# One VectorE rescale for queries and keys, in place of one on VectorE and one on GpSimd

## The edit

Queries and keys become the two halves of one buffer `rrkk`. One VectorE instruction per level, with hand-made access patterns, walks over the first-half keys and second-half queries of all blocks (128x1024 elements in all) and multiplies them by the matching halves of `dt`. GpSimd's `rescale_keys` and the semaphore `s_kup` go; level 0 has one VectorE instruction instead of two. GpSimd's other work keeps its order.

```diff
@@ -156,8 +156,8 @@
         tdh = sb("tdh", [P, N // 2])
         ee = sb("ee", [P, HALVES, N])
         dt = sb("dt", [P, 2 * HBS * L])
-        kk = sb("kk", [P, HBS, L])
-        rr = sb("rr", [P, HBS, L])
+        rrkk = sb("rrkk", [P, 2, HBS, L])
+        rr, kk = rrkk[:, 0], rrkk[:, 1]
         vv = sb("vv", [P, HBS, 2, HS])
         gg = sb("gg", [P, HALVES, N])
         rk = ee[:].rearrange("p h (b t) -> p (h b) t", b=B)
...
@@ -385,7 +385,6 @@
                     if n == 6:
                         pe.wait_ge(s_keep, before(step, KEPT) + 1)
                     pe.wait_ge(s_rup, before(step, 7) + n)
-                    pe.wait_ge(s_kup, before(step, 7) + n)
                 if n == 1:
                     pe.wait_ge(s_bon, through(step))
                 if n >= 2 and n - 2 < MASKED:
@@ -447,7 +446,6 @@
 
                 pe.wait_ge(s_keep, through(step, KEPT))
                 pe.wait_ge(s_rup, through(step, 7))
-                pe.wait_ge(s_kup, through(step, 7))
                 if later(step):
                     pe.wait_ge(s_state, before(step))
                 for hb in range(HBS):
@@ -788,7 +786,6 @@
                 act.wait_ge(s_wmm, through(step))
                 if later(step):
                     act.wait_ge(s_state, before(step))
-                    act.wait_ge(s_kup, before(step, 7))
                     act.wait_ge(s_rup, before(step, 7))
                     act.wait_ge(s_dec, before(step))
                 for h in range(HALVES):
@@ -1048,18 +1045,17 @@
                         v.wait_ge(dve_own, dve_did.total())
                 ins.then_inc(s_tree, 1)
 
-            def rescale_queries(step, n):
+            def rescale(step, n):
+
 
                 m = LEVELS[n]
+                pairs = HBS * L // (2 * m)
                 v.wait_ge(s_lev, before(step, 7) + n + 1)
                 if n:
                     v.wait_ge(s_rup, before(step, 7) + n)
-                over = dt[:, DT_AT[m]:DT_AT[m] + HBS * L // m].rearrange("p (n k two) -> p n k two", n=HBS, two=2)[:, :, :, 0]
-                r = rr[:].rearrange("p n (k two m) -> p n k two m", two=2, m=m)[:, :, :, 1, :]
-                if m > 1:
-                    v.tensor_tensor(r, r, bcast(over, m), ALU.mult).then_inc(s_rup, 1)
-                else:
-                    v.tensor_tensor(r[:, :, :, 0], r[:, :, :, 0], over, ALU.mult).then_inc(s_rup, 1)
+                both = bass.AP(rrkk, m, [[2 * HBS * L, P], [HBS * L - m, 2], [2 * m, pairs], [1, m]])
+                over = bass.AP(dt, DT_AT[m], [[2 * HBS * L, P], [1, 2], [2, pairs], [0, m]])
+                v.tensor_tensor(both, both, over, ALU.mult).then_inc(s_rup, 1)
 
             def keep_level(step, n):
 
@@ -1204,36 +1200,33 @@
 
             def levels(step, more=True, tail=True):
                 v.wait_ge(s_tree, through(step))
-                rescale_queries(step, 0)
-                lone = dt[:, DT_AT[1]:DT_AT[1] + HBS * L].rearrange("p (n two) -> p n two", two=2)[:, :, 1]
-                k = kk[:].rearrange("p b (n two) -> p (b n) two", two=2)[:, :, 0]
-                v.tensor_tensor(k, k, lone, ALU.mult).then_inc(s_kup, 1)
+                rescale(step, 0)
                 v.wait_ge(s_bonmm, through(step))
                 if later(step):
                     v.wait_ge(s_vb, before(step))
                 v.tensor_copy(bon[:].rearrange("p b (h q) -> p h b q", q=2), pair[0][:].rearrange("p (h b c) -> p h b c", h=HALVES, b=B)[:, :, :, 0:2]).then_inc(s_bon, 1)
                 keep_level(step, 0)
-                rescale_queries(step, 1)
+                rescale(step, 1)
                 keep_level(step, 1)
                 ffn_product(step, 0)
                 ffn_scale(step, 0)
-                rescale_queries(step, 2)
+                rescale(step, 2)
                 ffn_round(step, 0)
                 keep_level(step, 2)
                 ffn_product(step, 1)
-                rescale_queries(step, 3)
+                rescale(step, 3)
                 ffn_scale(step, 1)
                 keep_level(step, 3)
                 ffn_product(step, 2)
-                rescale_queries(step, 4)
+                rescale(step, 4)
                 ffn_round(step, 1)
                 if more:
                     head_stats(step + 1)
                 ffn_product(step, 3)
-                rescale_queries(step, 5)
+                rescale(step, 5)
                 if tail:
                     add_down(step - 1, 3)
-                rescale_queries(step, 6)
+                rescale(step, 6)
                 ffn_scale(step, 2)
                 ffn_scale(step, 3)
                 ffn_round(step, 2)
@@ -1310,15 +1303,6 @@
                 blocks = piece.rearrange("p (n k) -> p n k", k=BLOCK)
                 pool.tensor_tensor(blocks, blocks, bcast(wsc[:, n % 2, 0, :], BLOCK), ALU.mult).then_inc(s_wsc, 1)
 
-            def rescale_keys(step, n):
-
-                m = LEVELS[n]
-                pool.wait_ge(s_lev, before(step, 7) + n + 1)
-                pool.wait_ge(s_kup, before(step, 7) + n)
-                over = dt[:, DT_AT[m]:DT_AT[m] + HBS * L // m].rearrange("p (n two) -> p n two", two=2)[:, :, 1]
-                k = kk[:].rearrange("p b (n two m) -> p (b n) two m", two=2, m=m)[:, :, 0, :]
-                pool.tensor_tensor(k, k, bcast(over, m), ALU.mult).then_inc(s_kup, 1)
-
             def y_centre(step):
                 y3 = yy[:].rearrange("p b (h j) -> p (b h) j", j=HS)
                 pool.wait_ge(s_gnvar, through(step))
@@ -1368,25 +1352,16 @@
                     scale_hidden(step, u)
 
             def levels(step, more=True, tail=True):
-                pool.wait_ge(s_tree, through(step))
-                pool.wait_ge(s_rk, through(step))
-                rescale_keys(step, 1)
-                rescale_keys(step, 2)
                 scale_hidden(step, 0)
-                rescale_keys(step, 3)
-
                 pool.wait_ge(s_v, through(step))
                 pool.wait_ge(s_bon, through(step))
                 if later(step):
                     pool.wait_ge(s_y, before(step))
                 pool.tensor_tensor(vb.rearrange("p b (h q j) -> p (b h) q j", h=HALVES, j=HS), vv[:],
                                    bcast(bon[:].rearrange("p b (h q) -> p (b h) q", q=2), HS), ALU.mult).then_inc(s_vb, 1)
-                rescale_keys(step, 4)
                 scale_hidden(step, 1)
-                rescale_keys(step, 5)
                 if more:
                     head_rstd(step + 1)
-                rescale_keys(step, 6)
                 scale_hidden(step, 2)
 
             pool.memset(expo[:], -0.5)
```

More of the change, by code:

```diff
@@ L217, in build @@
         s_wmix, s_wxx = sem("s_wmix"), sem("s_wxx")
-        s_pinit, s_dx, s_xx, s_rk, s_kup, s_vb = sem("s_pinit"), sem("s_dx"), sem("s_xx"), sem("s_rk"), sem("s_kup"), sem("s_vb")
+        s_pinit, s_dx, s_xx, s_rk, s_vb = sem("s_pinit"), sem("s_dx"), sem("s_xx"), sem("s_rk"), sem("s_vb")
         s_lnr, s_yn, s_xq, s_hx, s_wsc = sem("s_lnr"), sem("s_yn"), sem("s_xq"), sem("s_hx"), sem("s_wsc")
```

## What the kernel has to compute

```python
x = L0_attn_x                                  # (4, 1024, 256) float32
xn = _layernorm(x, axis=-1)
x = x + _L0_attn_ref(xn, ...) + _L0_ffn_ref(xn, w_gate, w_up, w_down)

# in _L0_attn_ref: per batch (4) and head (4 heads of 64 channels)
decay = jnp.exp(-jnp.exp(w))
def step(S, inp):
    ri, ki, vi, di = inp
    kv = ki[:, None] * vi[None, :]
    y = ri @ (S + uh[:, None] * kv)
    S = di[:, None] * S + kv
    return (S, y)
```

## Where the time went without the edit

| | before |
|---|---|
| time, median of 3 runs | 760.6 us (758.65 to 762.16) |
| profiled execution: span in the trace (no device time of its own was recorded) | 756.8 us |
| TensorE busy (matmul) | 661.7 us, 87% |
| VectorE (DVE) busy | 632.4 us, 84% |
| ScalarE (ACT) busy | 291.1 us, 38% |
| GpSimd (POOL) busy | 335.2 us, 44% |
| keys' rescale on GpSimd, 48 times | 58.6 us |
| queries' rescale on VectorE at m > 1, 48 times | 42.4 us |

### Its profile

How to read it: one execution, slowest core, us unless ns; L and a number is a source line. 1 busy time by engine, 2 the same in 40 slices (tenths; PEclk the granted TensorE clock), 3 DMA queues, 4 the chain that set the end, 5 groups by cost and what they waited for, 6 DMA issues and landing times.

```text
span 756.8 us, 17222 instructions
## 1 busy us (share of the span) xinstructions
PE 661.7 (87%) x6873; PEld 481.5 (64%) x6873; DVE 632.4 (84%) x1093; ACT 291.1 (38%) x508; POOL 335.2 (44%) x245
## 2 busy tenths in 40 slices
PE   0386669999999999999999999999999999999986
PEld 0143558567767677567766587567766587576765
DVE  1799887799888898799888898889888898889773
ACT  1133045432635326442535235342535226343312
POOL 2356354533453355533553354632554344722540
PEclk9979799999999999999999999999999999999999
DMA  6100000000000000010000100000000100000000
GB/s 196 64 0 29 2 1 3 1 28 3 30 1 1 29 3 29 0 29 3 29 1 1 29 3 29 1 29 2 30 0 1 29 3 30 1 0 2 31 1 28
DMA packets 14081, 13.77 MB, mean 18 GB/s; under 512 B 1920, under 2 KB 13760, under 8 KB 14016
## 3 DMA queue, kind: packets, MB, share of 16 engines
q1 hardware_dynamic: 14016, 12.79, 5.3%
HBM read 8.60 MB, written 4.19 MB: 17 GB/s over the span
## 4 chain that ended last, share of the span: by engine, by line
DVE 32%; issue 24%; PE 17%; POOL 17%; ACT 6%; SPq 2%; DMA 1%; POOLq 0%; DVEq 0%; ACTq 0%
POOL xx L1293 5%; POOL kk L1320 4%; PE pair L336 3%; PE ft L375 3%; DVE xx L993 3%; DVE dt L1045 2%; DVE att L1079 2%; DVE att L1081 2%; DVE hv L909 2%; POOL xv L1274 2%; DVE hv L1009 2%; PE pair L459 2%; DVE hsc L1017 2%; DVE rr L1060 1%; PE pair L462 1%
## 5 line engine op out<-in xcount | busy, mean ns | idle before, releaser
L1293 POOL TENSOR_TENSOR xx<-xx,xnt 128x1024 f32<-128x1024 f32 x32 | 71.7, 2239 | 83.8 <-DVE xx L993 83.8
L1302 POOL TENSOR_TENSOR raw<-hv,hsc 128x352 f32<-128x352 f32 x64 | 50.8, 793 | 111.9 <-DVE hv L911 111.9
L375 PE MATMUL ft<-wdn,raw 128*128 128x256 f32 (+1 forms) x384 | 96.1, 392 | 3.5 <-ACT raw L732 3.5
L350 PE MATMUL gu<-wgu_hi,xqt_hi 128*128 128x352 f32 x256 | 89.6, 350 | 10.2 <-DVE hv L1009 10.2
L1320 POOL TENSOR_TENSOR kk<-kk,dt 128x512 f32<-128x512 f32 x48 | 58.6, 1221 | 87.5 <-PE pair L412 76.6
L336 PE MATMUL pair<-xx,wproj 128*128 128x512 f32 x192 | 91.3, 621 | 6.0 <-POOL xx L1293 6.0
L711 ACT ACTIVATE sg<-gu 128x352 f32<-128x352 f32 x64 | 29.7, 464 | 146.1 <-PE gu L350 146.0
L412 PE MATMUL pair<-rr,kk 64*64 64x64 f32 (+1 forms) x2880 | 69.1, 228 | 18.7 <-DVE bon L1214 9.9
L375 PEld LDWEIGHTS ft<-wdn,raw 128*128 128x128 f32 (+1 forms) x384 | 68.3, 189 | 25.6 <-issue 14.0
L350 PE MATMUL gu<-wgu_hi,xqt_lo 128*128 128x352 f32 x256 | 82.6, 323 | 0.0
L350 PE MATMUL gu<-wgu_lo,xqt_hi 128*128 128x352 f32 x256 | 82.5, 322 | 0.0
(11 more groups left out here) (146 smaller groups left out, 1341.4 us busy)
## 6 DMA issues: line engine op xcount, KB each, us to landing
xl<-in_x SPq DMA_DIRECT2D x8, 512.0 KB, 3.8
out<-raw SPq DMA_DIRECT2D x8, 512.0 KB, 2.8
raw<-in_w_gu SPq DMA_DIRECT2D x1, 1408.0 KB, 9.5
wproj<-in_w_proj SPq DMA_DIRECT2D x1, 1280.0 KB, 6.4
raw<-in_w_dn SPq DMA_DIRECT2D x1, 704.0 KB, 10.1
wblora<-in_b_lora SPq DMA_DIRECT2D x10, 32.0 KB, 1.8
walora<-in_w_lora SPq DMA_DIRECT2D x1, 160.0 KB, 3.0
wtdb<-in_td_b SPq DMA_DIRECT2D x2, 64.0 KB, 2.2
```

Of the source, the lines that this page charges most:

```text
L350: mm = pe.matmul(gu[:, part * 512:part * 512 + HI], xs[:, k, b * L:(b + 1) * L], ws[:, k, c0:c0 + HI], start=(n == 0), stop=(n == len(term ...
L375: mm = pe.matmul(dn, hxt[0:w, t, :], wdn[0:w, t, :], start=(t == 0), stop=(t == KT - 1))
L1293: pool.tensor_tensor(x3, x3, xnt0, ALU.add).then_inc(s_xx, 1)
L1302: pool.tensor_tensor(blocked(to), hidden_blocks(u), bcast(hsc[:, u % 2, 0, :], BLOCK), ALU.mult).then_inc(s_hx, 1)
```

## On the chip

Run time stayed within half a per cent, up by 0.42%.

| | before | after |
|---|---|---|
| time, median of 20 runs | 759.36 us (758.65 to 763.29) | 763.51 us (761.54 to 766.05) |
| ratio to before, 95% interval | | 1.0042 [1.003, 1.0053] |
| span of the profiled execution | 756.8 us | 762.9 us (device time 764.73) |
| TensorE busy | 661.7 us | 669.3 us |
| VectorE busy | 632.4 us | 644.2 us |

The account below looks back on a forecast made before the run. The prediction took VectorE to bound the levels stage: 3.2 - 1.2 - 0.4 = 1.6 us more per step, about half on the path, 0.8 x 8 = 6 us, giving 766.5 us, range 755 to 777.

Parts of the forecast that it names:

- VectorE is the tightest engine in the levels stage: Levels stage: VectorE busy 29.37 of 32 us, TensorE 28.92, GpSimd 13.10, so the change loads the engine without room.
- GpSimd's keys gate TensorE hardly anywhere but after the last level: Levels stage: TensorE seldom waits for GpSimd's keys; after the last level the joint instruction ends 0.36 us sooner for it.
- 0.54 us more on VectorE per level: Each of 48 rescales grows from 0.69 to 1.23 us on VectorE, 3.2 us per step; level 0 comes out even.
- The bonus product will come earlier and hold up the rescale at level 3: GpSimd's 2.36 us product starts about 1 us earlier, onto a VectorE rescale, taking most of a further microsecond away.
- 3.2 - 1.2 - 0.4 = 1.6: Per step: 3.2 us extra rescaling, less 1.2 from queries no longer held up, less 0.4 from TensorE's earlier start.
- some 1.6 us per step stay on VectorE, of which about half lie on the path: Short VectorE waits in the recurrence after the last level absorb some, leaving 0.8 x 8 = 6 us in all.
- the term of what is given back: Queries' rescale, averaging 883 ns beside GpSimd's, returns to 0.69 us when free: 1.2 us per step regained.
- TensorE's earlier start behind the last level: After the last level the joint rescale ends at 457.32 instead of 457.68, 0.36 us sooner for TensorE.
- The forecast of the other side: Other VectorE work (statistics, quantization) runs free, one handshake fewer per level: 0.6 us less per step, 756 us; faster by over 0.5%: 0.22.

## Looking back

### Why the forecast of slower was right and its size too large

**The outcome and its main cause.** The kernel went from 759.36 to 763.51 us (ratio 1.0042), because GpSimd, freed of the keys, did its bonus product (a 128x1024 multiply of 1.90 us) when VectorE rescaled after level 3, and that rescale took 2.38 us in place of 1.22. With nothing changed but this product moved ahead, the kernel took 755.65 us, 0.7% less than the kernel before beside it (ratio 0.993 [0.9904, 0.9956]). Without the collision the change is a gain. The scan goes through seven levels (0 to 6) in each of 8 chunks, and the levels stage is the time from level 0's rescale to the last product on VectorE, `y_bonus`. In a steady chunk (1 to 6) it takes 31.59 us before, 31.80 after and 30.75 with the product moved, so the collision costs 1.05 us and the rest of the change gives back 0.84.

**Prices per steady chunk**, from the kernel that leaves out the keys' scaling from level 1 on and has the product moved (levels stage 29.85 us): keys on GpSimd, as before, 31.59 - 29.85 = 1.74; keys on VectorE, undisturbed, 30.75 - 29.85 = 0.90; the collision 31.80 - 30.75 = 1.05. The sum of the change is -1.74 + 0.90 + 1.05 = +0.21 us. Six such chunks make 1.2 us, and the last chunk adds 1.2: up to level 6 it loses 0.69 us, much as the others do (0.72 in chunk 4), but behind level 6 it loses 0.54 where they gain 0.52, since its `y_bonus` never waited for TensorE. That is 2.5 of the 3.2 us that the ratio gives, or of the 4.15 between the medians; the rest lies in the first chunk or the end, where the clock varies by more than this, and is not settled.

**"VectorE is the tightest engine in the levels stage": right up to level 6's rescale, wrong behind it.** From level 0's rescale to level 6's the change cost 0.72 us in chunk 4 (24.65 to 25.37), and 1.07 us came back there when the collision was taken away (24.30). Behind level 6's rescale TensorE's recurrence set the pace of the kernel before in the steady chunks (`y_bonus` waited 0.51 us for it), and there the change gained 0.52 us (6.99 to 6.47), although VectorE had more to do.

**"GpSimd's keys gate TensorE hardly anywhere but after the last level": right.** Forecast there were 0.36 us sooner, measured 0.52: TensorE's idle time before its recurrence was 1.10 us, ended by GpSimd's keys, and is 0.58 after, and in the whole trace of before it waited for the keys' rescale nowhere else (7.7 us in 7 times). With the product moved and level 6's keys alone put back on GpSimd the steady chunk lost 0.53 us, and that idle time went from 0.58 to 1.11.

**"0.54 us more on VectorE per level": right** (1.22 us for 0.68 to 0.69). Of these 3.2 us per chunk 0.90 showed up in the steady chunks' time where nothing held the rescales up.

**"The bonus product will come earlier and hold up the rescale at level 3": right, but not in the sum.** Forecast as most of a microsecond, it was 1.16 us of the instruction and 1.05 of the path. The forecast named it and then left it out: its 3.2 - 1.2 - 0.4 = 1.6 has no entry for it. It is the term that decided the sign.

**The step that failed: "some 1.6 us per step stay on VectorE, of which about half lie on the path", 6 us in all; the steady chunk lost 0.21 us.** Three things were wrong in it. First, the term of what is given back was mis-sized. The forecast counted the hold-ups of the queries' rescale alone (1.2 us per chunk) and named those of other VectorE work only as the way to the other side. They were there in the trace of before: 1.01 in place of 0.17 us for the last instruction of the statistics, 1.33 in place of 0.53 for a quantization step, 1.64 us per chunk together. Both run free in the kernel after. Second, the new hold-up of 1.16 us was missing from the sum. These two nearly cancel, so that the time on VectorE came out near the forecast by luck: its instructions in chunk 4's levels stage add up to 31.09 us before and 32.50 after, 1.41 more. Third, the share on the path. TensorE's earlier start behind the last level is no VectorE time, but it stood in VectorE's sum and was halved with it; measured, it came off in full, -0.52 us against +0.72 up to level 6.

**The direction was luck in part.** The terms that the forecast added up do not make the kernel slower: with the collision removed VectorE's instructions add up to 31.36 us, 0.27 more than before, and the steady chunk is 0.84 us shorter. In chunk 4, where it is 0.87, 0.52 of it lies behind level 6's rescale and 0.35 ahead of it; which waits gave the 0.35 was not traced.

**The forecast of the other side**, that GpSimd's absence would free other VectorE work and bring 756 us, was the right mechanism with one thing in its way: with the collision removed the kernel took 755.65 us. How much of that gain is other VectorE work set free was not measured by itself.

**How the two engines meet.** In this trace a VectorE multiply with both inputs in SBUF started 0.60 us after a GpSimd multiply and ended 1.08 us after it; where VectorE started first, by 0.04 us, GpSimd's 1.05 us rescale took 1.55 and VectorE's stayed at 0.69. A masked copy whose data came from PSUM ran beside the same product at its usual 2.48 us, a reduction at 0.53. The Trainium skill says this in "SBUF — State Buffer", section "Who interferes with whom": a VectorE instruction with two SBUF inputs contends with a GpSimd instruction that reads SBUF, the ports that they share are an exclusive lock, and the order of issue decides which of the two blocks, while a VectorE instruction with at most one SBUF input outside the two-port modes does not contend. The rows agree. It also lists `tensor_scalar` among the operations that can enter such a mode when their operands allow it; here one of 128x4 elements took 1.01 us beside GpSimd's keys and 0.17 alone, which fits.

**The control.** With the bonus product moved ahead in the kernel before, the time stayed (761.2 us, ratio 1.0005 [0.9984, 1.0025]): the quantization step ran free, but the queries of levels 1 and 4 met GpSimd's keys instead (1.78 for 1.47 and 1.50 for 0.68 us). So the 0.7% gain belongs to the change and the move together. With the product moved, two VectorE instructions in place of the joint one kept most of it (steady stage 31.03 us against 30.75 with one and 31.59 before).

**The best version found** does the keys of levels 2 and 4 on GpSimd, the rest jointly on VectorE, and the bonus product first: 753.08 us, ratio 0.9891 [0.9866, 0.9916] to before.

### What to carry to other kernels

When work is taken off GpSimd, look at what GpSimd does next: its later instructions slide forward, and one that slides onto a VectorE instruction with two SBUF inputs can cost more than the move gains; here one reordered product turned 0.4% slower into 0.7% faster. To price such a move, add up from the trace all VectorE instructions that run longer than their usual time beside GpSimd's, not only those of the line that changes, and price what TensorE's waits give back by itself: here the two did not follow each other. And try the split place by place, since the same instruction on GpSimd cost 0.53 us per chunk after level 6, next to nothing after level 3, and saved 0.48 after levels 2 and 4 together.

### What the runs showed of the hardware that was not expected

A VectorE instruction of 128x4 elements, 0.17 us when free, took 1.01 us beside GpSimd's rescale, which had started 0.07 us before it: the small instruction ended at 453.46 us and the rescale of 1.05 us at 453.43, so the hold-up here was as long as the rest of the other engine's instruction, six times the small one's own length. Hold-ups were also hard to schedule away one at a time: in the kernel before, with the bonus product moved ahead, freeing 0.80 us at one instruction brought back 0.31 and 0.82 us at two others.
